# Attention with a woven-in feed-forward: binades and rounding of the h tile move to another place in VectorE's order

**Trace summary.** The page is one execution under the profiler, slowest core; times in us unless marked ns, Lnnn a source line. Parts: engine busy times, 40 slices in busy tenths (PEclk is TensorE's granted clock), DMA queues, the critical chain, the costliest instruction groups (busy, mean ns, idle before and its releaser), DMA issues. The chain is left out here.

```text
span 2374.3 us, 42501 instructions
## 1 busy us (share of the span) xinstructions
PE 2169.1 (91%) x13914; PEld 1433.7 (60%) x13914; DVE 1745.6 (74%) x4355; ACT 1495.1 (63%) x2635; POOL 1594.5 (67%) x1756
## 2 busy tenths in 40 slices
PE   3999999999999999999999659999999999996994
PEld 2666666666666666666666336666666666664883
DVE  6766666667666766676676458888888888884995
ACT  4545454455445544544454638888898888896883
POOL 5666666666666666666676726888888788883563
PEclk9999999999999999999999969999999999998997
DMA  5000000000000000000000010000000000000554
GB/s 180 23 2 2 3 4 2 2 4 2 3 2 3 2 3 2 4 2 3 2 2 1 28 30 10 17 11 20 16 11 16 17 12 16 7 7 28 163 163 141
DMA packets 59060, 57.50 MB, mean 24 GB/s; under 512 B 9953, under 2 KB 44193, under 8 KB 58721
## 3 DMA queue, kind: packets, MB, share of 16 engines
q1 hardware_dynamic: 52800, 42.54, 6.0%
q0 software_dynamic: 4992, 10.30, 1.3%
q10 hardware_dynamic: 1056, 2.10, 0.3%
HBM read 36.31 MB, written 18.60 MB: 23 GB/s over the span
## 5 line engine op out<-in xcount | busy, mean ns | idle before, releaser
L728 ACT ACTIVATE probT<-score_t 128x512 f32<-128x512 f32 (+3 forms) x768 | 335.0, 488 | 561.4 <-PE score_t L578 557.2
L993 POOL TENSOR_TENSOR prob_sum<-prob_sum,probT 128x1024 f32<-128x1024 f32 (+3 forms) x256 | 415.9, 1624 | 51.3 <-ACT probT L728 28.0
L824 DVE TENSOR_REDUCE neg_part<-work 128x2 f32<-128x1024 f32 (+3 forms) x256 | 250.1, 1020 | 96.2 <-PE work L558 96.2
L590 PE MATMUL av<-probT,v_sb 128*64 128x512 f32 (+3 forms) x1536 | 288.4, 496 | 0.0
L1616 PE MATMUL l_bank<-l_h,l_w 128*128 128x512 f32 x512 | 230.5, 593 | 1.0 <-ACT l_x L1720 1.0
L1748 DVE TENSOR_SCALAR l_xhat<-l_bank,l_mv,l_rstd 128x128 f32<-128x128 f32 x512 | 173.2, 401 | 46.6 <-POOL l_rstd L1508 42.3
L1665 ACT ACTIVATE l_h<-l_bank,l_col 128x512 f32<-128x512 f32 x256 | 175.2, 686 | 23.5 <-PE l_bank L1583 22.4
L590 PEld LDWEIGHTS av<-probT,v_sb 128*64 128x64 f32 x1536 | 96.0, 136 | 140.9 <-issue 111.3
L1000 POOL TENSOR_TENSOR prob_sum<-probT 128x768 f32<-128x768 f32 x64 | 136.0, 2125 | 54.0 <-ACT probT L728 54.0
L985 POOL TENSOR_SCALAR_AFFINE_SELECT probT<-probT 128x256 f32<-128x256 f32 x256 | 120.0, 469 | 71.9 <-ACT probT L728 71.9
L824 DVE TENSOR_REDUCE neg_max<-work 128x2 f32<-128x256 f32 (+3 forms) x128 | 103.3, 826 | 85.2 <-PE work L558 85.2
(11 more groups left out here) (301 smaller groups left out, 6058.7 us busy)
## 6 DMA issues: line engine op xcount, KB each, us to landing
e_w_raw<-in_e_w SPq DMA_DIRECT2D x46, 256.0 KB
sorted_rows<-sink SPq DMA_DIRECT2D x1, 6072.0 KB, 19.3
e_rows<-sorted_rows SPq DMA_DIRECT2D x23, 264.0 KB, 3.3
l_w<-in_l_w SPq DMA_DIRECT2D x16, 256.0 KB, 2.7
resid<-in_x SPq DMA_DIRECT2D x4, 512.0 KB, 7.6
ffn_x_raw<-in_x SPq DMA_DIRECT2D x32, 64.0 KB, 1.8
out<-resid SPq DMA_DIRECT2D x8, 256.0 KB, 2.5
w_raw<-in_wqkv SPq DMA_DIRECT2D x1, 1536.0 KB, 8.4
```

What stands on the lines that cost most here:

```text
L590: ins = pe.matmul(av[half(h), c0:CH], v_sb[:, t // 2 % 2, j, t % 2 * P + h * DH:t % 2 * P + h * DH + DH], probT[:, n % RING, h, c0:CH], st ...
L728: act.activation(probT[:, n % RING, h, c0:CH], st[:, (2 * n + h) % 3, c0:CH], ACT.Exp, scale=SCALE)\
L824: slots.release(dve.tensor_reduce(to.rearrange("p h a -> p (h a)"), work[:, slots.at("rows", n, r), :, 0:width], AX.X, ALU.max, negate=Tru ...
L993: pool.tensor_tensor(to, to, slot, ALU.add).then_inc(summed.sem, 1)
```

**Starting point.**

- median of 3 runs: 2376.46 us
- profiled execution, its own time: 2376.14 us
- span of the profile: 2374.3 us
- PE (TensorE matmul) busy: 2169.1 us, 91%
- DVE (VectorE) busy: 1745.6 us, 74%
- ACT (ScalarE) busy: 1495.1 us, 63%
- POOL (GpSimd) busy: 1594.5 us, 67%
- odd turn, 426.24 to 468.40 us: 42.16 us, PE busy 40.51 us
- even turn, 388.40 to 426.24 us: 37.84 us, PE busy 37.09 us

**Task.**

```python
xn = _layernorm(x, axis=-1)                     # x is 4 x 1024 x 128
x = x + attention(xn) + ffn(xn)                 # 16 heads of 64, causal; FFN 128 -> 352 -> 128
...                                             # 8 layers of linear attention and 8 experts follow

def fp4_quant_dequant(x):                       # blocks of 16 along the last dimension
    scale = jnp.maximum(jnp.max(jnp.abs(xb), axis=-1, keepdims=True) / 6.0, 1e-12)
    xn = xb / scale
    idx = jnp.searchsorted(_MID, jnp.abs(xn))   # nearest value of the FP4 grid
    return (_GRID[idx] * jnp.sign(xn) * scale).reshape(shape)

def ffn(x):
    gate, y = fp4_linear(x, w_gate), fp4_linear(x, w_up)
    h = jax.nn.silu(gate) * y
    return fp4_linear(h, w_down)                # quantizes h with fp4_quant_dequant
```

**Change tried.** Binades of h (`ffn_binades_h`) ran in step 2, behind the output sum of step 2 where there is one. They now run ahead of that output sum in even turns, and otherwise (odd turns and turn 0) in step 3, behind that step's row maxima. Rounding (`ffn_round_h`) stays in step 3 but comes ahead of the copy of v (`keep_v`). Nothing else is changed.

```diff
                     if step == 2 and then:
                         split_neg(n, 0)
+                    if now and step == (2 if second(t - 1) else 3):
+                        ffn_binades_h(t)
                     if step == 2 and second(t - 1):
                         add_out(t - 1, 1)
+                    if step == 3 and now:
+                        ffn_round_h(t)
                     if step in (3, 4) and then and n % 2 == 0:
                         keep_v(n, step - 3)
                     if step == 5 and second(t):
                         add_out(t, 0)
-                    if step == 2 and now:
-                        ffn_binades_h(t)
-                    if step == 3 and now:
-                        ffn_round_h(t)
                     if step == 4 and then:
                         ffn_clamp(n)
```

**Forecast.** TensorE was taken to set the pace in the attention stage; two waits, 12.6 + 5.9 = 18.5 us at most, less 1.5 us in even turns and some step-4 wait, gave 16 us off 2376.5: 2360 us, range 2354 to 2371.

**Effect.** Run time went down by 0.77%.

The kernel after takes 2359.47 us, the median of 4 runs (2355.54 to 2360.74), against 2375.86 us for the kernel before in the same set (4 runs, 2374.78 to 2380.42). The ratio is 0.9923, with a 95% interval of 0.9908 to 0.9938: 16.4 us faster by the medians. The span of the profiled execution fell from 2374.3 to 2356.5 us.

The account below looks back on a forecast made before the run.

Parts of the forecast that it names:

- TensorE sets the pace: Attention stage: TensorE bounds the time and stands still only where the PSUM buffer it needs next has not been read out.
- the sums that start at 441.70 us: Odd turns: GpSimd's sums, 2.43 us each and running on to 446.55 us, taken to hold up the second binades instruction.
- all four instructions fit: Odd turns: all four feed-forward instructions go into VectorE's 5.66 us hole before the copy of v, even with two held up.
- The prediction's time for their end, 447.9 us: Odd turn: with two instructions held up until 446.55 us, the others end near 447.9 us, ahead of the copy at 448.88 us.
- 16 us would come off, not 18.5: Both TensorE waits in odd turns go, 12.6 + 5.9 = 18.5 us at most; 16 us is taken off 2376.5.
- some wait of step 4 would stay: Step 4: part of TensorE's wait stays; no size of its own was given.
- even turns would lose 1.5 us: Even turns: binades ahead of the output sum cost TensorE 1.5 us at most over 15 turns.
- even turns might lose up to 0.1 us each: Each even turn: TensorE feels 0.1 us at most of the output sum's delay.
- the 1.0 us of the prediction: Even turns: the output sum, which waited 1.92 us for TensorE, is delayed 1.0 us if binades are held up.
- The way to the other side: GpSimd holds up three or four moved instructions; late copy and output sum lose over 18.5 us: about 2382 us; slower 0.07.

**Why the prediction was right.**

The main cause, shown: in each odd turn VectorE's second binades instruction (binades are the powers of two of the h tile's values; two instructions find them) started 0.24 us behind the start of a GpSimd sum of 2.46 us and was held up by it: it took 2.42 us in place of 0.34 us. The row maxima behind it came late, so that TensorE stood still 0.84 us before the denominators' matmul. In the kernel before, GpSimd's sum, and TensorE's two waits in that turn:

```profile
439.10 2.46 POOL L1000 TENSOR_TENSOR prob_sum<-probT 128x1024 f32<-128x1024 f32 x1 [1.73 <-ACT probT L728]
```

```profile
442.94 1.08 PE L598 MATMUL work<-prob_sum,ones 128*64 128x512 f32 x4 [0.84 <-DVE neg_part L824]
...
452.29 0.33 PE L605 MATMUL work<-ident,neg_cols 128*128 128x128 f32 x1 [0.39 <-DVE neg_part L824]
```

Over 15 odd turns the first wait is 12.6 of the 18.5 us by which the attention stage became shorter. A second, separate wait gave about 4.5 us: rounding stood between the copy of v and the next row maxima, and TensorE waited 0.39 us for these before a transpose; 0.10 us of that is left. The other 1.45 us are a fall of TensorE's busy time in the stage (1197.58 to 1196.13 us), whose cause stays open.

With the binades moved alone the first wait went and the second stayed (2361.5 us); with rounding moved alone the second fell to 0.10 us and the first stayed (2371.0 us); the kernel before stood at 2377.6 us in the same set. With the GpSimd sum beside the binades cut to 16 of its 512 columns per head, the old order lost the first wait with no instruction of VectorE moved (2362.3 us).

Point by point:

- That TensorE sets the pace and stands still only for PSUM buffers was right: in the attention stage of the kernel before, all of TensorE's waits above 0.15 us but one (0.5 us) are for row maxima that had not yet been read out of a buffer, and the stage lost 18.5 us, 17.05 us of them TensorE's idle time.
- The prediction saw that GpSimd holds up the binades, but took it from the sums that start at 441.70 us. The instruction had almost ended by then (441.76 us); the sum that held it up is the one ahead of those, from 439.10 us.
- That all four instructions fit into the time for which VectorE waits ahead of the copy of v was right, and narrowly: two are held up (2.00 and 2.46 us), two take 0.53 us each, and they end 0.13 us ahead of the copy in the turn shown, 0.13 to 0.15 us in all 15. Nearly the whole of it is used. The prediction's time for their end, 447.9 us, is 0.3 us more than its terms give (446.55 + 0.52 + 0.52 = 447.59 us), yet it is what came: in the kernel after they end 1.34 us behind GpSimd's sums (442.59 against 441.25 us), and 446.55 + 1.34 = 447.89 us.
- That 16 us would come off, not 18.5, because some wait of step 4 would stay and even turns would lose 1.5 us, was right in the first part: of the transpose's wait, which is for the maxima of step 4, 1.4 us stayed. The even turns' 1.5 us did not come, and the 1.45 us of busy time were in no term. The median fell by 16.4 us, the span by 17.8 us; the runs of the kernel after spread over 5 us, so the agreement of 16 with 16.4 is partly luck.
- That even turns might lose up to 0.1 us each was too careful: they have 37.84 us before and 37.85 us after. In all of them but one the binades' second instruction now takes about 2.4 us instead of 0.34 us. The output sum behind it comes later, but by 0.66 us and not by the 1.0 us of the prediction (15.39 us into the turn instead of 14.73 us), and TensorE has time for that. The timeline of VectorE in an even turn of the kernel after in which the instruction is held up, and of TensorE there:

```profile
475.03 2.38 DVE L890 TENSOR_SCALAR ffn_h_tmp<-ffn_h_tmp 128x352 f32<-128x352 f32 x1
477.34 0.68 DVE L879 TENSOR_TENSOR resid<-resid,work 128x512 f32<-128x512 f32 x1
478.48 1.56 DVE L824 TENSOR_REDUCE neg_part<-work 128x2 f32<-128x1024 f32 x2 [0.47 <-PE work L558]
```

```profile
478.05 0.39 PE L558 MATMUL work<-k_high,q_low 64*128 64x512 f32 x2
478.28 0.22 PE L549 MATMUL work<-k_high,q_high 64*128 64x128 f32 x2
```

The output sum ends at 477.34 + 0.68 = 478.02 us, and the row product that refills its buffer starts at 478.28 us, right behind the product before it. 0.26 us were left. The maxima behind still wait 0.47 us for TensorE, so nothing was passed on.

- The way to the other side, a copy of v over a microsecond late because three or four instructions are held up, did not come about: from the moved instructions' start GpSimd has two sums in that stretch, and each held up one of them. Even where three were held up, with rounding moved alone (2.42, 1.28 and 2.57 us), the copy still waited 1.89 us for TensorE.

The Trainium skill, "SBUF — State Buffer", section "SBUF: two separate sides", says that GpSimd and those VectorE instructions that run in a 2-port mode or have two SBUF inputs take a shared pair of SBUF ports as an exclusive lock, and that whichever starts first keeps it for its whole length while the other fully blocks. The trace agrees as to the block: 0.34 us became 2.38 to 2.47 us beside a sum of 2.4 us, and was 0.34 us again when the sum was cut to 0.31 us. The binades' second instruction has one SBUF input; no run here shows in which mode it ran.

**What to carry to other kernels.**

When an instruction takes several times its usual length in one place (2.42 us against 0.34 us), look at what runs beside it on the other engine, and at what stands behind it in its own engine's order: it is the one behind, here the row maxima that free a PSUM buffer, that pays. In this kernel such an instruction needed no shorter form; it needed a place where its engine would have waited anyway, with room for the hold-up and not only for its own length. Judge the move by the waits of the engine that sets the pace, since VectorE's busy time rose by 49 us in a kernel that became 16 us faster.

**What the runs showed of the hardware that was not expected.**

About a tenth of a microsecond decided whether an instruction was held up. In two even turns of the kernel after, VectorE (first fence) and GpSimd (second fence):

```profile
396.26 0.34 DVE L890 TENSOR_SCALAR ffn_h_tmp<-ffn_h_tmp 128x352 f32<-128x352 f32 x1
```

```profile
396.29 2.54 POOL L1000 TENSOR_TENSOR prob_sum<-probT 128x1024 f32<-128x1024 f32 x1 [2.00 <-ACT probT L728]
```

```profile
474.79 2.42 POOL L1000 TENSOR_TENSOR prob_sum<-probT 128x1024 f32<-128x1024 f32 x1 [1.72 <-ACT probT L728]
```

At 396.26 us VectorE's instruction started 0.03 us ahead of the sum and took 0.34 us; in the other turn the sum had started 0.24 us ahead of it, and the instruction took 2.38 us. In the odd turns of the kernel after it started 0.09 us behind a sum and was held up as well. When it came free was the same each time: all 45 second binades instructions of the two kernels that were held up ended 0.20 us after the sum they met, however long after the sum's start they had begun (441.76 against 441.56 us in the odd turn before).

The row maxima, which read PSUM, did not lengthen beside the sums: none took over 1.228 us in either kernel, though the widest ones, of 1.21 to 1.23 us, often ran beside one.
